# Second slot pass: the softmax sums of the second attention move from between chunks 0 and 1 to behind chunk 5

## The diff under test

The wait for `sc_ready`, the sum over the 17 slots and the reciprocal, all on VectorE, leave their place behind the weighting of chunk 0 and stand at the end of the loop's pass for c == NC - 3, that is, behind the weighting and the additions of chunk 5, the sixth. Nothing else changes.

```diff
--- before.py
+++ after.py
@@ -1308,9 +1308,6 @@
 
                         sums_b(0, 0)
                         weigh(0, 0)
-                        dve.wait_ge(sc_ready, 1)
-                        link(nc.vector.tensor_reduce(den, sc[:, :, :].rearrange("p s n -> p n s"), AX.X, ALU.add))
-                        link(nc.vector.reciprocal(den, den))
                         added = 0
                         for c in range(1, NC):
                             before, after = PV_ADDED[c]
@@ -1327,6 +1324,10 @@
                             for t in range(added + before, added + before + after):
                                 add_pv(t, t % 2)
                             added += before + after
+                            if c == NC - 3:
+                                dve.wait_ge(sc_ready, 1)
+                                link(nc.vector.tensor_reduce(den, sc[:, :, :].rearrange("p s n -> p n s"), AX.X, ALU.add))
+                                link(nc.vector.reciprocal(den, den))
 
                         dve.wait_ge(att_back, 16 * BATCH)
                         dve.wait_ge(gate_ready, 1)
```

## The computation

```python
# attention with 44 fixed offsets, 16 heads of 8; offsets of 256 and over meet only padding
scores = stack([einsum('bhnd,bhnd->bhn', q, shift(k, off)) * scale for off in OFFSETS], -1) + pos_bias.T[None, :, None, :]
attn = softmax(scores, axis=-1)
out  = sum(attn[..., i:i+1] * shift(v, off) for i, off in enumerate(OFFSETS))
s = (out * sigmoid(xn @ w_gate + b_gate)) @ w_out + b_out

# soft mixture of 64 experts with 32 slots each
logits = (einsum('tzd,ed->tze', xn, phi_w) + phi_b).reshape(t, z, n, p)
D, C = softmax(logits, axis=3), softmax(logits, axis=2)
Y_tilde = einsum('npd,ndH->npH', tanh(norm(einsum('tznp,tzd->npd', D, xn))), expert_w) + expert_b
g = silu(einsum('tznp,npH->tzH', C, Y_tilde))
x = x + s * g
```

## Baseline

| what | value |
|---|---|
| time, median of 3 runs | 563.61 us (562.61 to 564.13) |
| the profiled execution's own time | 565.45 us |
| its span in the profile | 563.7 us |
| busy: PE, DVE, ACT, POOL | 80%, 75%, 43%, 66% |
| chain that ended last, by engine | POOL 37%, DVE 10%, PE 6%, issue 5%, ACT 3% |
| second slot pass with the tail | from about 398 us to the end |

### Its profile

The page is one execution under the profiler, slowest core; times in us unless marked ns, Lnnn a source line. Parts: engine busy times, 40 slices in busy tenths (PEclk is TensorE's granted clock), DMA queues, the critical chain, the costliest instruction groups (busy, mean ns, idle before and its releaser), DMA issues.

```text
span 563.7 us, 7946 instructions
## 1 busy us (share of the span) xinstructions
PE 450.4 (80%) x2605; PEld 347.8 (62%) x2605; DVE 425.3 (75%) x707; ACT 244.1 (43%) x495; POOL 374.7 (66%) x240
## 2 busy tenths in 40 slices
PE   3945989997650586999999968988974999987592
PEld 3933767765540363554555527888963999977592
DVE  6592644573239949999999967995989778889964
ACT  2315455555353255666665654501560232330240
POOL 5007435573773017999999995950778999999207
PEclk9967979999895599999999999998987999998987
DMA  7712223411121049992000000000000000000312
GB/s 215 222 39 82 59 55 76 77 35 39 52 58 28 0 195 154 167 267 38 0 0 0 0 0 2 0 12 0 1 1 0 2 1 0 1 0 1 111 39 76
DMA packets 29189, 29.64 MB, mean 53 GB/s; under 512 B 3827, under 2 KB 24819, under 8 KB 28518
## 3 DMA queue, kind: packets, MB, share of 16 engines
q1 hardware_dynamic: 26886, 24.58, 17.8%
q0 software_dynamic: 2272, 4.66, 3.7%
HBM read 20.37 MB, written 8.86 MB: 52 GB/s over the span
## 4 chain that ended last, share of the span: by engine, by line
POOL 37%; DVE 10%; PE 6%; issue 5%; ACT 3%; POOLq 0%; DVEq 0%
POOL l_Z L1029 10%; POOL prod L1068 8%; POOL l_Z L1025 8%; POOL l_q L1075 5%; PE l_acc L1410 4%; DVE prod L1257 1%; DVE l_xs L1281 1%; DVE sc L1263 1%; POOL l_ew L1058 1%; POOL sc L1080 1%; DVE l_ew L1299 1%; DVE xn L1257 1%; PE l_acc L1463 1%; ACT sc L1191 1%; POOL l_ew L1060 1%
## 5 line engine op out<-in xcount | busy, mean ns | idle before, releaser
L314 POOL DMA_INDIRECT l_xg<-l_x_d,l_source x39 | 38.4, 984 | 58.6 <-PE l_lg L446 28.3
L1373 PE MATMUL l_acc<-l_Z,l_xs 128*128 128x512 f32 x128 | 63.2, 616 | 7.6 <-POOL l_Z L1029 6.9
L1025 POOL TENSOR_TENSOR l_Z<-l_Z,l_am 128x1024 f32<-128x1024 f32 x32 | 61.3, 1915 | 5.5 <-DVE g_ffn L1222 5.5
L1068 POOL TENSOR_TENSOR prod<-sc,l_v 128x2048 f32<-128x2048 f32 (+15 forms) x16 | 60.1, 3755 | 5.1 <-ACT sc L1194 3.2
L1029 POOL TENSOR_TENSOR l_Z<-l_Z,l_sr 128x1024 f32<-128x1024 f32 x32 | 61.4, 1919 | 1.5 <-DVE l_sr L1228 1.5
L1441 PE MATMUL l_lg<-xhl,ph 128*128 128x256 f32 (+1 forms) x128 | 48.8, 381 | 0.0
L1121 ACT ACTIVATE l_Z<-l_Z 128x1024 f32<-128x1024 f32 x32 | 33.9, 1060 | 26.5 <-POOL l_Z L1025 26.5
L1361 PE MATMUL l_lg<-ph,l_xth 128*128 128x512 f32 x64 | 43.2, 675 | 1.8 <-DVE g_ffn L1222 1.7
L1114 ACT ACTIVATE l_Z<-l_lg 128x1024 f32<-128x1024 f32 x32 | 32.7, 1023 | 22.4 <-PE l_lg L1364 22.4
L1219 DVE TENSOR_REDUCE l_am<-l_Z 128x32 f32<-128x1024 f32 x32 | 38.0, 1188 | 5.5 <-ACT l_Z L1114 4.7
L1373 PEld LDWEIGHTS l_acc<-l_Z,l_xs 128*128 128x128 f32 x128 | 21.7, 189 | 32.0 <-issue 20.0
(11 more groups left out here) (296 smaller groups left out, 1287.7 us busy)
## 6 DMA issues: line engine op xcount, KB each, us to landing
l_y_d<-l_yo SPq DMA_DIRECT2D x39, 64.0 KB
a_qkv_d<-sc SPq DMA_DIRECT2D x2, 1024.0 KB, 4.8
x_res<-in_x SPq DMA_DIRECT2D x4, 256.0 KB, 3.8
sc<-in_gating SPq DMA_DIRECT2D x1, 1024.0 KB, 8.3
sc<-in_up SPq DMA_DIRECT2D x1, 1024.0 KB, 10.6
l_x_d<-xn SPq DMA_DIRECT2D x4, 256.0 KB, 6.6
prod<-in_phiT SPq DMA_DIRECT2D x1, 1024.0 KB, 4.8
a_qkv_d<-prod SPq DMA_DIRECT2D x1, 1024.0 KB, 8.8
```

Source lines behind the costliest of these rows:

```text
L314: nc.gpsimd.indirect_dma_start(xg[:, j % X_SLOTS, :], None, xd, bass.IndirectOffsetOnAxis(ap=source[:, j:j + 1], axis=0)).then_inc(x_got[j ...
L1025: nc.gpsimd.tensor_tensor(zhalf(v), zhalf(v), over_slots(am, v), ALU.subtract).then_inc(zs, 1)
L1068: nc.gpsimd.tensor_tensor(prod[:, k, :, off:], sc[:, t:t + 1, off:].broadcast_to([P, HD, SEQ - off]), vv[:, :, 0:SEQ - off], ALU.mult).the ...
L1373: last = nc.tensor.matmul(acc_p[:, n, :], xs[:, k, :], Z[:, k, n * BANK:(n + 1) * BANK], start=False, stop=True, skip_group_check=True)
```

## A guess before measuring

GpSimd's products were taken to limit VectorE's gain up to the sixth chunk, VectorE to be the bound behind it: 9.6 - 1.8 - 1.1 = 6.7 us, added to 563.6 gives 570.3 us, range 568.6 to 571.9.

## Timing with the edit

Change in run time: +1.4%.

| what | before | after |
|---|---|---|
| time, median of 4 runs | 563.87 us (562.61 to 564.68) | 571.51 us (570.84 to 572.69) |
| the profiled execution's own time | 565.45 us | 571.61 us |
| its span in the profile | 563.7 us | 569.9 us |
| from the start of product 0 to the start of chunk 7's sums | 110.5 us | 116.9 us |
| from there to the end | 35.3 us | 35.5 us |

The ratio of the times is 1.014, with a 95% interval of 1.0114 to 1.0166, so the change makes the kernel slower by 6.4 to 9.4 us. The two traces differ by 6.2 us in span and 6.4 us in the stage that the change touches. The medians differ by 7.6 us. The traced execution of the kernel before took 565.45 us, 1.6 us above its median, and that of the changed kernel 0.1 us above its own; why the first took longer is open.

What follows compares the result with a forecast made beforehand.

Steps and rivals of the forecast that it cites:

- GpSimd would hold back nearly all of VectorE's head start: Chunks 1 to 5: GpSimd gains only the 1.86 us before product 2, so 1.8 us arrives behind the sixth chunk.
- chunk 1's sums would come 8 to 9 us earlier with its reciprocals: VectorE at chunk 1: sums, reciprocals and weighting come 8 to 9 us earlier once the work leaves.
- the half sums take part in this: Chunks 2 to 4: GpSimd's half sums stand between its products and help use up VectorE's lead; no separate size given.
- 9.6 us would go back in with only a wait of 1.1 us to set against them: Behind the sixth chunk: VectorE is the bound, takes 9.6 us more and loses only 1.10 us of idling.
- the stalled product 14 does no harm: GpSimd behind the sixth chunk: product 14 waits for late addition 12 but is ready before weighting 6 ends.
- TensorE's logits of chunk 7 just fit: TensorE before chunk 7's sums: its logits move with sums 6 and just fit; slower logits would give a larger time.
- the delay passes whole to the end: From chunk 7's sums on: they set denominators, last outputs, gate and tail, so all 6.7 us reaches the end.

## Looking back

### Why the prediction was right

The kernel got slower because about 9.6 us of VectorE's work, the sum over the 17 slots and its reciprocal, moved from a place where VectorE had time to spare to one where it sets the pace. With this work left out altogether the kernel took 562.54 us, 2.0 us less than the kernel before in the same runs: that is all that the work cost between chunks 0 and 1. In the traces the changed kernel needed 8.4 us more than the one without the work to reach the sums of chunk 7, the last; that is what it cost behind chunk 5. The difference, 6.4 us, is the measured loss of this stage. The prediction gave 570.3 us and 568.6 to 571.9; the kernel took 571.51 us.

The pass takes its tokens in chunks 0 to 7. Beside them GpSimd makes the attention's sixteen products, 0 to 15, and VectorE adds each of them into PSUM; product t waits for addition t-2. GpSimd also makes half of the sums of chunks 0 to 4 (half sums), which TensorE reads before VectorE can take a chunk's reciprocal. Step by step:

- **That GpSimd would hold back nearly all of VectorE's head start** held. Counted from the start of product 0, VectorE's reciprocal of chunk 1 came 8.8 us sooner, that of chunk 2 only 5.6, of chunk 5 only 1.5, and the addition before the moved work 1.90 us, where 1.8 had been forecast. GpSimd works almost without a gap from product 0 on, and the change removes one wait of 1.86 us from it. When its additions for products 1 to 8 were cut to stubs, about 17 us less work, the head start lasted through chunk 5, and the change, which had cost 7.6 us, saved 3.1 us. In the traces this stage saved 2.2 us, and TensorE's clock in one stretch was worth about 2.4 us, so the lighter GpSimd accounts for the loss being gone and hardly for the gain.
- **That chunk 1's sums would come 8 to 9 us earlier with its reciprocals** missed for the sums, without effect on the time. They came 10.8 us sooner, as VectorE's wait of 1.09 us before the moved reduction vanished from the old place too. VectorE then waited 2.06 us for product 0, and the reciprocal came 8.8 us sooner, as forecast.
- **That the half sums take part in this** held: between 430 and 490 us TensorE, which had not waited for them before, waited for GpSimd three times, 4.7 us in total.
- **That 9.6 us would go back in with only a wait of 1.1 us to set against them** held nearly: 9.59 us from the start of the moved reduction to chunk 6's sums, and 1.28 us less from there to chunk 7's. The wait gives 1.10, and the reduction of chunk 6, 7.03 us where it had been 7.29, gives 0.26; the additions give 0.09 back. This term was undersized by 0.2 us. The sum from rows is then 9.59 - 1.90 - 1.28 = 6.41 us, against 6.7 forecast and 6.42 measured.
- **That the stalled product 14 does no harm** held. It waited 6.74 us, and its addition still found it ready. With the work placed still later, behind chunk 6, the stall was gone and the kernel took 571.62 us, no less.
- **That TensorE's logits of chunk 7 just fit** held, narrowly. TensorE idled 10.69 us before them and its granted clock was 0.53 from 515 to 525 us, but the last exponentials ended at 533.72 us, 0.65 us before chunk 7's sums began. With the work behind chunk 6 this clock was 1.00 and the loss was the same, so the clock is no part of it.
- **That the delay passes whole to the end** held: 35.3 us from chunk 7's sums to the end before, 35.5 after.

The prediction's point is 1.2 us under the median, and the median is only 0.4 us inside the range. Its sum fits the two traces. The difference lies between traces and medians: the traced execution of the kernel before took 565.45 us, 1.6 us above the median of its runs, that of the changed kernel 571.61 us, 0.1 above its own, and no run here says why. That the median still fell inside the range is in part luck.

The profile's page alone points elsewhere: PE is busy 80% of the span, DVE 75%, POOL 66%, and the chain that ended last is put down to POOL with 37% and to DVE with 10%. The Trainium skill, "Perfetto Trace Analysis", section "Optimization Strategy", says that the most-contended engine can change over a kernel's course and that gaps are to be read within the regime of interest. The traces agree: in the kernel before, GpSimd was busy 15.77 of the 16 us from 466 to 482, with VectorE at 12.69; in the changed kernel VectorE was busy 18.32 of the 18.60 us from 515.8 to 534.4, with GpSimd at 6.87.

### What to carry to other kernels

Before moving work along an engine's queue, ask of both places which engine sets the pace there. Follow the head start to the next place where the engine already waits for another one: it can arrive there no earlier than that other engine does. Here GpSimd lost a wait of 1.86 us, and 1.90 of VectorE's 9.6 us arrived. A large new wait on an engine, as GpSimd's 6.74 us here, is no evidence of a cost; what counts is whether its result came late for somebody. A free place is one whose work, left out, doesn't shorten the kernel: a run without the work measures that directly.

### What the runs showed of the hardware

- TensorE's clock made an idle stretch costlier than its length. After some 8 us of idling its granted clock over 431 to 436 us was 0.67 in the kernel before and 0.50, the lower of its levels (1.2 GHz of 2.4), in the same kernel with GpSimd's additions cut to stubs, and the exponentials of that chunk came 1.3 us later in the second. In both kernels the sets of four logits matmuls started 0.88 us apart at the lower level and 0.48 us apart at the higher; the first kernel was back at the higher one some three sets earlier. Without the idling the clock was 1.00. With the stubs, moving VectorE's work behind chunk 5 ended this idling, and VectorE's head start over the kernel with the stubs alone grew by the clock from 8.7 to 11.15 us. The Trainium skill, "TensorE: Matmul & The Clock Gate", section "What's actually happening", says that the array runs at one of two rates, 1.2 or 2.4 GHz, and that being busy releases the throttle; the granted clocks agree.
- VectorE's two longest reductions were slower where GpSimd was at work beside them. The one over 4096 elements took 7.27 to 7.37 us with GpSimd's products beside it and 7.00 to 7.06 us with GpSimd idle or nearly so; the one over 4352 took 7.77 us beside them and 7.48 us without. No run isolates this, and it isn't shown that GpSimd is the cause.
- GpSimd's products of almost the same size took two clearly different times, the same within 0.1 us in all six traces: 3.79, 3.76 and 3.71 us for offsets 2, 3 and 6 (2032, 2024 and 2000 elements), but 4.54 and 4.48 us for offsets 4 and 8 (2016 and 1984). The cause is open.
